# Expert routing: logits in one reduction, difference on GpSimd, and another order of ScalarE's copies

**Profiler page.** How to read it: one execution, slowest core, us unless ns; L and a number is a source line. 1 busy time by engine, 2 the same in 40 slices (tenths; PEclk the granted TensorE clock), 3 DMA queues, 4 the chain that set the end, 5 groups by cost and what they waited for, 6 DMA issues and landing times.

```text
span 402.1 us, 6955 instructions
## 1 busy us (share of the span) xinstructions
PE 375.9 (93%) x2252; PEld 328.0 (82%) x2252; DVE 296.7 (74%) x604; ACT 230.3 (57%) x463; POOL 184.2 (46%) x207
## 2 busy tenths in 40 slices
PE   6798899999989898889999999999999999999996
PEld 6587789999879888778788878888878888888885
DVE  6689688798778866767777767676876766666674
ACT  4789876567656454656566464545554455554531
POOL 5978454513663113647453353554434435353420
PEclk9999999999999999989999999999999999999999
DMA  5911101110001000233332313234234354343201
GB/s 128 269 35 54 50 13 49 52 47 0 2 4 24 17 11 2 79 78 122 97 83 72 109 40 98 55 110 133 78 91 141 105 163 130 105 126 119 91 1 52
DMA packets 22731, 30.51 MB, mean 76 GB/s; under 512 B 10984, under 2 KB 13800, under 8 KB 22696
## 3 DMA queue, kind: packets, MB, share of 16 engines
q1 hardware_dynamic: 22424, 29.81, 25.5%
q10 hardware_dynamic: 272, 0.26, 0.2%
HBM read 27.57 MB, written 1.18 MB: 72 GB/s over the span
## 4 chain that ended last, share of the span: by engine, by line
PE 53%; DVE 4%; issue 3%; POOL 1%; ACT 1%; DVEq 0%; ACTq 0%; POOLq 0%
PE bank L1407 15%; PE bank L1409 15%; PE bank L1408 15%; PE bank L1304 2%; PE bank L1327 1%; PE bank L1285 1%; POOL wl L617 1%; PE bank L1265 1%; DVE h_t L1109 1%; DVE t_t L1092 1%; PE bank L1497 1%; DVE t_t L1082 1%; PE bank L1359 0%; DVE mx L982 0%; PE bank L1317 0%
## 5 line engine op out<-in xcount | busy, mean ns | idle before, releaser
L617 POOL TENSOR_TENSOR wl<-wraw,wh 128x768 fp32r<-128x768 f32 x48 | 88.9, 1851 | 100.5 <-DVE hl L1114 100.5
L1407 PE MATMUL bank<-xh,wh 128*128 128x512 f32 (+1 forms) x280 | 106.0, 379 | 2.6 <-DVE t_t L1082 2.3
L1409 PE MATMUL bank<-xh,wl 128*128 128x512 f32 (+1 forms) x280 | 100.2, 358 | 0.0
L1408 PE MATMUL bank<-xl,wh 128*128 128x512 f32 (+1 forms) x280 | 100.2, 358 | 0.0
L718 ACT ACTIVATE hh<-h_t 128x512 fp32r<-128x512 f32 (+1 forms) x72 | 40.3, 559 | 80.4 <-DVE h_t L1109 70.9
L1114 DVE TENSOR_TENSOR hl<-h_t,hh 128x512 fp32r<-128x512 f32 (+1 forms) x72 | 45.0, 624 | 23.9 <-ACT hh L718 23.8
L1407 PEld LDWEIGHTS bank<-xh,wh 128*128 128x128 f32 x280 | 53.1, 190 | 10.5 <-issue 2.8
L1082 DVE SCALAR_TENSOR_TENSOR t_t<-s_t,bank 128x512 f32<-128x512 f32 (+1 forms) x72 | 42.8, 595 | 23.9 <-ACT s_t L862 23.5
L1409 PEld LDWEIGHTS bank<-xh,wl 128*128 128x128 f32 x280 | 53.0, 189 | 8.0
L1408 PEld LDWEIGHTS bank<-xl,wh 128*128 128x128 f32 x280 | 53.2, 190 | 6.8
L1304 PEld LDWEIGHTS bank<-vbd,pts 128*128 128x128 f32 x384 | 49.0, 191 | 2.6
(11 more groups left out here) (123 smaller groups left out, 579.9 us busy)
## 6 DMA issues: line engine op xcount, KB each, us to landing
wraw<-w SPq DMA_DIRECT2D x54, 384.0 KB, 3.1
msk<-wt_out SPq DMA_DIRECT2D x14, 256.0 KB
kbd<-khl SPq DMA_DIRECT2D x80, 8.0 KB
kbd<-khl SPq DMA_DIRECT2D x40, 16.0 KB
x<-x_in SPq DMA_DIRECT2D x2, 256.0 KB, 3.6
ctx_v<-ctx_in SPq DMA_DIRECT2D x2, 256.0 KB, 6.5
x<-x_in SPq DMA_DIRECT2D x1, 512.0 KB, 5.9
out<-x SPq DMA_DIRECT2D x4, 128.0 KB, 3.0
```

The costliest lines, as they stand in the source:

```text
L617: ops.tensor_tensor(wl[:, slot, :], src, wh[:, slot, :].bitcast(F32), ALU.subtract).then_inc(F.w_split, 1)
L1407: nc.tensor.matmul(o, wh[:, slot, w_sl], rh, start=first, stop=False, skip_group_check=reopened)
L1408: nc.tensor.matmul(o, wh[:, slot, w_sl], rl, start=False, stop=False, skip_group_check=reopened)
L1409: return nc.tensor.matmul(o, wl[:, slot, w_sl], rh, start=False, stop=stop, skip_group_check=reopened)
```

**Timings so far.**

| what | value |
|---|---|
| time, median of 3 runs | 404.77 us (403.8 to 405.21) |
| profiled execution: its time, its span | 404.27 us, 402.1 us |
| TensorE busy (matmul) | 375.9 us, 93% |
| VectorE busy | 296.7 us, 74% |
| ScalarE busy | 230.3 us, 57% |
| GpSimd busy | 184.2 us, 46% |
| mean granted clock of TensorE | 0.995 |

**Reference program.**

```python
router_logits = x @ gate_w.T                      # x is the layer-normed stream
sel_w, sel_e = top_k(router_logits, 8)
masked_w = zeros.at[rows, sel_e].set(softmax(sel_w))
h = silu(x @ w_gate.T) * (x @ w_up.T)             # every expert
h = h * masked_w[:, :, None]
out = einsum('tei,ehi->th', h, w_down)
```

**Patch.** The two parts of the logits are added in one reduction straight from PSUM instead of a copy and an addition. The low part of h of the routed step comes right behind that on VectorE, ahead of the top 8, instead of behind the whole of `route`. The difference of logits and maximum goes from VectorE to GpSimd, with a semaphore for the top 8. On ScalarE the copy of the transposed routing weights goes ahead of the copy of the expert weights two steps after the routing, and the layer norm of tile 4 goes from the end of step 23 into step 24, behind the output copy of the fourth pass.

```diff
@@ -326,6 +326,7 @@
     def __init__(self, sem):
         self.gw_split = sem("r_gw_split")
         self.logits_done = sem("r_logits_done")
+        self.top_ready = sem("r_top_ready")
         self.d_ready = sem("r_d_ready")
         self.e_ready = sem("r_e_ready")
         self.w_ready = sem("r_w_ready")
@@ -663,6 +664,13 @@
             def tick(k, n):
                 tick0(n) if k == 0 else tick1(k - 1, n)
 
+            def route_difference(h):
+                pool.wait_ge(R.top_ready, HT * (h + 1))
+                if h:
+                    pool.wait_ge(R.wt_done, h)
+                ops.tensor_tensor(ew[:], lg[:], top[:, :, 0:1].to_broadcast([P, HT, EXPERTS]), ALU.subtract
+                                  ).then_inc(R.d_ready, 1)
+
             half = 4 * BATCH * VW // 2
             ops.memset(vbd0[:, half:], 0.0).then_inc(v_zeroed[0], 1)
             ops.memset(one[:], 1.0).then_inc(neg_ready, 1)
@@ -694,6 +702,8 @@
                     w_low(F0 + m)
                 for k, n in beside(s, 1):
                     tick(k, n + 1)
+                if s in ROUTED:
+                    route_difference(ROUTED.index(s))
                 if s == 4:
                     ops.memset(wts[:].bitcast(F32), 0.0).then_inc(R.wt_zero, 1)
                 if s == 6:
@@ -937,12 +947,13 @@
                 for k, n in beside(s, 0):
                     tick(k, n + 1)
                 m = s - MOE0 + PREP
+                if s - 2 in ROUTED:
+                    route_high(ROUTED.index(s - 2))
                 if 0 <= m < 2 * MC:
                     w_high(F0 + m)
-                if s - 2 in ROUTED:
-                    route_high(ROUTED.index(s - 2))
                 if s == MOE0:
                     take_out(QP - 1)
+                    layer_norm(A[1], HT)
                 round_h(s)
                 if s - 2 in ROUTED:
                     route_out(ROUTED.index(s - 2))
@@ -952,7 +963,7 @@
                     take_out(pass_of(s) - 1)
                 for k, n in beside(s, 1):
                     tick(k, n + 1)
-                if s + 4 in START:
+                if s + 4 in START and s + 1 != MOE0:
                     layer_norm(A[1], START[s + 4] * HT)
                 if s + 2 in START:
                     layer_norm(A[1], START[s + 2] * HT + 1)
@@ -1144,16 +1155,15 @@
                 dve.wait_ge(R.logits_done, h + 1)
                 if h:
                     dve.wait_ge(R.wt_done, h)
-                parts = bank[A[1].m_bank(h * HT)][:, 2 * P:4 * P].rearrange("p (t r e) -> p t r e", r=2, e=EXPERTS)
-                routing.link(ops.tensor_copy(lg[:], parts[:, :, 0]))
-                routing.link(ops.tensor_tensor(lg[:], parts[:, :, 1], lg[:], ALU.add))
+                parts = bank[A[1].m_bank(h * HT)][:, 2 * P:4 * P].rearrange("p (t r e) -> p t e r", r=2, e=EXPERTS)
+                done = routing.mark(ops.reduce_sum(lg[:], parts, AX.X))
+                split_h(ROUTED[h])
+                routing.wait(done)
                 for t in range(HT):
-                    done = routing.mark(ops.max(top[:, t, :], lg[:, t, :]))
-                routing.wait(done)
-                ops.tensor_tensor(ew[:], lg[:], top[:, :, 0:1].to_broadcast([P, HT, EXPERTS]), ALU.subtract
-                                  ).then_inc(R.d_ready, 1)
-
-            def route_choose():
+                    ops.max(top[:, t, :], lg[:, t, :]).then_inc(R.top_ready, 1)
+
+            def route_choose(h):
+                dve.wait_ge(R.top_ready, HT * (h + 1))
                 for t in range(HT):
                     done = routing.mark(ops.match_replace(rep[:, t, :], top[:, t, :], lg[:, t, :], NEG))
                 routing.wait(done)
@@ -1190,7 +1200,7 @@
             for s in range(STEPS):
                 if s == MOE0 + 1:
                     add_quarter(BACK_AT[s])
-                if s:
+                if s and s - 1 not in ROUTED:
                     split_h(s - 1)
                 if s in START:
                     tick1(START[s], 0)
@@ -1205,7 +1215,7 @@
                     weigh(s)
                 multiply(s)
                 if s - 1 in ROUTED:
-                    route_choose()
+                    route_choose(ROUTED.index(s - 1))
                     route_norm(ROUTED.index(s - 1))
                 for k, n in beside(s, 1):
                     tick(k, n + 1)
```

**Effect.** The kernel needs nearly the same time, 0.38% less.

The changed kernel took 403.4 us (median of 6, 403.13 to 403.62) beside 405.19 us of the kernel before (6 runs): ratio 0.9962, 95% interval 0.9947 to 0.9976. A second comparison, made later, gave 403.18 us (12 runs, 402.71 to 403.41) beside 403.67 us (23 runs, 403.09 to 405.3): ratio 0.9980, 0.9967 to 0.9993.

A forecast was written before the change was run, and what follows sets the result against it. TensorE, busy for 93% of the span, was taken as the bound. An earlier spread (1.27 us) and a kept clock (1.54 us) gave 2.8 us; allowing a little loss, 402.1 us, 2.7 below 404.77, range 400.9 to 403.7.

The forecast's parts named there:

- The copy of the turned routing weights on ScalarE starts sooner: First routing, before the first expert pass: copy starts when the transposes end, 1.27 us sooner, and the spread with it.
- The clock stays full behind a gap of some 0.7 us: Two stretches after TensorE's wait for the first spread: clock no longer granted at 0.73 and 0.50, saving 1.54 us.
- the sum: Earlier spread at the first expert pass, 1.27 us, and clock kept full behind it, 1.54 us: together 2.8 us.
- The two terms: At the first expert pass: spread 1.27 us sooner, and 1.54 us from a clock that stays full behind the shorter gap.
- "a little": Possible loss behind the gap at the first spread, given as the reason for forecasting 2.7 us below 404.77.
- the first term of the sum: At the first expert pass, the copy of the routing weights and the spread come 1.27 us sooner.
- the way that was named to no gain: Late low expert weights on POOL make TensorE wait before the third expert step; clock falls there, 405.5 us; no separate chance.
- The routing on VectorE counts for nothing: First routing: one reduction and earlier low part of h shorten the 0.72 us wait at 165.20, but nothing is counted.

**Why the prediction was right about the copy and wrong in its sum.**

The main cause of the measured gain is TensorE's clock. The spread is the matmul that lays the routing weights over the rows at the first expert step; the change shortens TensorE's wait before it from 1.99 to 0.77 us, and with that none of its 18 runs shows the longer time of a fallen clock. In the kernel before the clock fell in 21 of 52 runs whose mean clocks were recorded, at a price of 1.5 us (403.23 us with the clock kept and 404.76 with it fallen, medians of 29 of these runs). Filling this wait in the kernel before with eleven transposes whose results are not used, and nothing else, left none of 12 runs at the longer time either (403.12 to 403.82 us). With the clock kept on both sides the change is worth 0.4 us (403.18 beside 403.61), because nearly all that the earlier spread brings is given back in a new wait.

- **The copy of the turned routing weights on ScalarE starts sooner, and the spread with it, by 1.27 us: right.** With ScalarE's new order alone put into the kernel before, the spread came 1.22 us sooner, with the whole change 1.55 (from 8.56 to 7.01 us after the same matmul of step 23).
- **The clock stays full behind a gap of some 0.7 us, worth 1.54 us: right in mechanism, wrong in being certain.** The two levels of the kernel before are 1.53 us apart. That the sizes meet so well is in part luck: the sum left out the next stretch, where the clock was still at 0.92 and which adds 0.16 by the same reckoning, while the traces have 1.26 us for the fall (15.42 us for a stretch of work with the clock fallen, 14.16 with the gap filled). And the prediction took one profiled execution for all: in 31 of 52 runs the clock did not fall. Against a mixture of levels the term is worth only its share.

```profile
176.00:178.00 2.00, 2.00 (x9) 1.59 (x9) 1.97 (x4) 0.47 (x1) 1.01 (x1) 0.92 0.76 197
```

- **The two terms add up to 2.8 us, with "a little" lost behind the gap: this step failed.** The sum left out a new wait of TensorE of 1.21 us, for the low part of h (`hl`) of step 24, the first expert step. The layer norm of tile 4, moved behind the output copy, held up GpSimd's query split, which waited 2.61 us for it. The weight subtraction behind the split then ran at 173.56 to 175.40, and VectorE's subtraction for `hl`, both of whose inputs lie in SBUF, took 1.92 us instead of 0.68. With the weight subtraction put ahead of the query split `hl` took 0.68 us again, the wait went, and the kernel took 401.5 us; with the layer norm put back instead, `hl` took 0.68 us too. The wait is as long as the first term of the sum, the 1.27 us of the earlier spread, and cancels it: ScalarE's new order alone needed 14.17 us for the stretch in which the kernel before needs 14.16 with the clock kept.
- **In the way that was named to no gain, GpSimd, held by the query split behind the late layer norm, finishes the next expert weights too late: near to what happened.** But it expected TensorE to wait for the weights before the third expert step. TensorE did not wait for them; the collision with VectorE came first, and it cost 1.21 us, where the prediction put 3.4 us between its two times (402.1 and 405.5).
- **The routing on VectorE counts for nothing, as the transposes of the routing weights wait for those weights: right for this part alone, wrong in its reason.** With VectorE's and GpSimd's part alone the ratio was 1.0005 (0.9987 to 1.0023). Yet the transposes came 0.34 us sooner. In the kernel before the weights were ready at 168.41 (168.12 plus 0.29), 0.35 us ahead of the transposes at 168.76: these follow the last up matmul of step 24. In the changed kernel that slack is nearly gone, with the weights ready at 168.87 and the transposes at 168.93. Once ScalarE's order was changed as well, the spread gained from it (from 7.34 to 7.01 us after the same matmul), and that is the 0.3 us that the change wins with the clock kept.

```profile
168.12 0.29 DVE L1167 SCALAR_TENSOR_TENSOR ew<-ew,esum 128x128 f32<-128x128 f32 x1
```

The Trainium skill, SBUF — State Buffer, section "SBUF: two separate sides", says that a VectorE operation with two SBUF inputs and a GpSimd operation that reads SBUF cannot run at once: the one that starts second is blocked for the whole of the first. The trace agrees: `hl` ended 0.55 us after GpSimd's operation of 1.84 us, which is all but 0.13 of the 0.68 us that it takes alone, and with GpSimd's operation moved away it took 0.68 us. The kernel before already had a smaller case of it: a subtraction of 128x128 with both inputs in SBUF takes 0.50 us in the first routing, where it starts at 166.73 beside GpSimd's weight subtraction (165.22 to 167.07) and ends 0.16 us after that, and 0.29 us in the second, where GpSimd is idle.

```profile
165.22 1.85 POOL L617 TENSOR_TENSOR wl<-wraw,wh 128x768 fp32r<-128x768 f32 x1 [1.67 <-DVE hl L1114]
...
166.73 0.50 DVE L1160 TENSOR_TENSOR rep<-rep,lg 128x128 f32<-128x128 f32 x1
...
287.81 0.29 DVE L1160 TENSOR_TENSOR rep<-rep,lg 128x128 f32<-128x128 f32 x1
```

The operations with one input in PSUM were not held, as here in the changed kernel, where both run beside the next weight subtraction:

```profile
176.03 1.85 POOL L618 TENSOR_TENSOR wl<-wraw,wh 128x768 fp32r<-128x768 f32 x1 [0.63 <-DVE hl L1125]
...
176.58 0.69 DVE L1103 TENSOR_TENSOR t_t<-bank,t_t 128x512 f32<-128x512 f32 x1
...
177.38 0.69 DVE L1120 TENSOR_TENSOR h_t<-bank,t_t 128x512 f32<-128x512 f32 x1
```

What stays open: the part of the program ahead of step 23 differed by up to 0.8 us between profiles, with nothing changed in it. Why the clock falls behind this wait in some executions and not in others is not shown either.

**What to carry to other kernels.**

When an operation moves on one engine, follow what it releases on the others up to the next instruction on the critical path, and look there for VectorE operations with both inputs in SBUF beside GpSimd's: their durations are not constants. Before a fall of the clock is priced from one profile, look at the mean clock of many runs, since a fall that comes in part of them is worth that part. A repair can then be as small as the order of two pieces of work on GpSimd: with the weight subtraction ahead of the query split the changed kernel took 401.5 us, without that 403.2 and 403.4 (medians of separate comparisons).

**What the runs showed of the hardware that was not expected.**

- The same wait lets the clock fall in one execution and not in the next. After a wait of 1.99 us for the spread the profile of the kernel before shows a granted clock of 0.73 and then 0.50 (1.2 GHz) in stretches of 2 us; after 2.27 us, in the kernel with VectorE's and GpSimd's part of the change alone, the profile shows 1.00 (2.4 GHz). Over runs the longer time of a fallen clock came in 21 of 52 with the 2.0 us wait, in 7 of 10 with 2.3, in 3 of 10 with 1.8 and in none of 46 with 0.8 (the 46 are of four kernels; each wait is that of one profile of its kernel).
- A subtraction on VectorE of 128x512 elements took 1.92 us instead of 0.68 while a GpSimd subtraction of 1.84 us, also from SBUF, ran, and its recorded duration holds the time in which it was blocked: the profile shows no idle time on VectorE, only a longer operation.
